# Decoder layer: the rounded halves of the next group's value weights made on ScalarE

**Profiler page.** One profiled execution on the slowest core, in us unless ns is written; L12 is line 12 of the kernel. 1 busy time (PEld: TensorE's weight loads), 2 busy tenths in 40 slices (PEclk: granted clock), 3 DMA queues, 4 the chain that ended last, 5 costly groups with the idle time before them and its releaser, 6 DMA issues.

```text
span 1060.8 us, 16675 instructions
## 1 busy us (share of the span) xinstructions
PE 1023.6 (96%) x5408; PEld 851.8 (80%) x5408; DVE 812.1 (77%) x2779; ACT 378.4 (36%) x1149; POOL 147.0 (14%) x127
## 2 busy tenths in 40 slices
PE   8998998889999999999999999999999999999896
PEld 7876676768888888888888888888888888888684
DVE  7338888887887788778877886887688768885767
ACT  3127777543333333233323333333333233333231
POOL 2602213422001100000000000000101010000000
PEclk9999999999999999999999999999999999999899
DMA  7101101111220112011201110121022102100002
GB/s 254 60 21 40 51 11 42 40 39 54 66 75 17 46 55 60 13 42 55 60 13 42 55 60 13 54 60 48 8 64 62 40 3 64 62 1 1 1 1 79
DMA packets 33028, 48.62 MB, mean 46 GB/s; under 512 B 5057, under 2 KB 12225, under 8 KB 32961
## 3 DMA queue, kind: packets, MB, share of 16 engines
q1 hardware_dynamic: 30096, 46.67, 14.4%
q10 hardware_dynamic: 2864, 1.22, 0.4%
HBM read 45.78 MB, written 2.10 MB: 45 GB/s over the span
## 4 chain that ended last, share of the span: by engine, by line
PE 72%; DVE 15%; ACT 8%; issue 3%; DMA 0%; SPq 0%; DVEq 0%; ACTq 0%
PE bank L979 21%; PE bank L980 20%; PE bank L981 20%; ACT sc L458 5%; PE bank L1201 5%; PE bank L1212 4%; DVE pt L848 4%; DVE sc L762 1%; ACT sc L528 1%; DVE r_q L878 1%; PE bank L987 1%; DVE r_q L784 1%; ACT kt L409 1%; DVE r_q L590 1%; DVE st L613 1%
## 5 line engine op out<-in xcount | busy, mean ns | idle before, releaser
L848 DVE STREAM_TRANSPOSE pt<-sc 32x128 f32<-32x128 f32 x1008 | 305.1, 303 | 15.0
L306 POOL TENSOR_TENSOR bm<-maskb,pb 128x512 f32<-128x512 bf16 x64 | 75.0, 1172 | 721.0 <-DVE nmx L829 696.9
L509 ACT COPY qt<-bank 128x512 f32<-128x512 f32 x64 | 37.6, 588 | 293.4 <-PE bank L981 293.4
L528 ACT ACTIVATE sc<-sc,nmx 128x128 f32<-128x128 f32 x256 | 99.8, 391 | 82.1 <-DVE nmx L829 82.1
L979 PE MATMUL bank<-r_q,r_c 128*128 128x512 f32 x256 | 105.5, 412 | 1.1 <-DVE r_q L590 0.5
L820 DVE TENSOR_TENSOR r_o<-bank,r_o 128x512 fp32r<-128x512 f32 x64 | 44.1, 690 | 80.4 <-ACT r_o L523 68.3
L979 PE MATMUL bank<-r_q,r_o 128*128 128x512 f32 x256 | 101.2, 395 | 4.4 <-DVE r_o L820 4.3
L979 PE MATMUL bank<-r_x,r_a 128*128 128x512 f32 x256 | 100.0, 391 | 1.5 <-ACT vals L435 0.8
L980 PE MATMUL bank<-r_q,r_o 128*128 128x512 f32 x256 | 100.6, 393 | 0.0
L981 PE MATMUL bank<-r_q,r_o 128*128 128x512 f32 x256 | 100.6, 393 | 0.0
L981 PE MATMUL bank<-r_q,r_c 128*128 128x512 f32 x256 | 100.3, 392 | 0.0
(11 more groups left out here) (162 smaller groups left out, 1878.8 us busy)
## 6 DMA issues: line engine op xcount, KB each, us to landing
ring<-in_xv SPq DMA_DIRECT2D x32, 256.0 KB, 2.7
ring<-in_xq SPq DMA_DIRECT2D x32, 256.0 KB, 2.9
ring<-in_xk SPq DMA_DIRECT2D x32, 256.0 KB, 2.7
ring<-in_xo SPq DMA_DIRECT2D x32, 256.0 KB, 2.9
ring<-in_ctx_t SPq DMA_DIRECT2D x8, 256.0 KB, 2.6
pb<-in_pos SPq DMA_DIRECT2D x32, 64.0 KB, 2.4
out_x<-acc SPq DMA_DIRECT2D x8, 256.0 KB, 2.0
vals<-in_conv_w SPq DMA_DIRECT2D x2, 768.0 KB, 8.8
```

The source lines that it names most:

```text
L306: nc.gpsimd.tensor_tensor(bm[:, q % 2, :, :], maskb[:, HB * n:HB * n + HB, :], pb[:, h, :].unsqueeze(1).broadcast_to((P, HB, P)), ALU.add)\
L509: nc.scalar.copy(qt[:], J0[:, :]).then_inc(xq_sb, 1)
L528: nc.scalar.activation(t, t, ACT.Exp, scale=-1.0, bias=nmx[:, 0, b:b + 1], accum_out=sums[:, 0, b:b + 1]).then_inc(xs_exp, 1)
L848: ins = nc.vector.transpose(pt[j * SQ:(j + 1) * SQ, 0, :].rearrange("p (b q) -> p b q", b=HB)[:, :, i * SQ:(i + 1) * SQ], scb[i * SQ:(i + ...
```

**Old kernel.**

| What | Value |
|---|---|
| Median of three runs | 1064.66 us (1063.52 to 1064.85) |
| Profiled execution, its own time | 1062.64 us |
| Span of the profile | 1060.8 us |
| PE (TensorE matmul) busy | 1023.6 us, 96% |
| DVE (VectorE) busy | 812.1 us, 77% |
| ACT (ScalarE) busy | 378.4 us, 36% |
| POOL (GpSimd) busy | 147.0 us, 14% |
| Chain that ended last | PE 72%, DVE 15%, ACT 8% |

**Computes.**

```python
def _L0_xattn_ref(hidden_states, key_value_states, attention_mask, position_bias, ln_weight, w_q, w_k, w_v, w_out):
    B, LQ, LK, D, H, DH = (2, 128, 128, 512, 32, 128)
    x = _rmsnorm(hidden_states, ln_weight)
    b, lq, _ = x.shape
    lk = key_value_states.shape[1]
    h_q = (x @ w_q.T).reshape(b, lq, H, DH)
    h_k = (key_value_states @ w_k.T).reshape(b, lk, H, DH)
    h_v = (key_value_states @ w_v.T).reshape(b, lk, H, DH)
    score = jnp.einsum('bqhd,bkhd->bhqk', h_q, h_k) + position_bias[None]
    m = attention_mask[:, None]
    score = jax.nn.softmax(jnp.where(m, score, -jnp.inf), axis=-1)
    score = jnp.where(m, score, 0.0)
    attn = jnp.einsum('bhqk,bkhd->bqhd', score, h_v).reshape(b, lq, H * DH)
    return hidden_states + attn @ w_out.T

# in reference(); x already holds the self-attention's result:
x = x + _L0_xattn_ref(_layernorm(x, axis=-1), ctx_4096, mask_BxSxS2_bk0, ...)
```

**Modification.** ScalarE makes the four rounded halves of the next group's value weights in its queue behind the evacuation of q = 3, waiting for the loads itself. VectorE keeps the four remainders at the head of its q = 4, each behind a wait for its rounded half. The other twelve weight tiles of a group stay as they were.

```diff
+            def values_next(g):
+
+                for s in range(GROUP):
+                    pos = G0 + PER_GROUP + SLOT["v"][s]
+                    act.wait_ge(w_ld[slot_of(pos)], 16 * (pos // RING + 1) + PER_GROUP // RING * 16 * g)
+                    nc.scalar.activation(group_item(SLOT["v"][s])[2], ring[:, slot_of(pos), :], ACT.Copy)\
+                        .then_inc(w_hi, 1)
+
             quarter(0, 0, False, True)
             first_quarters_split(*FIRST_SPLITS[0])
             for b in range(HB, B):
@@ -540,9 +548,13 @@
                 quarter(q, q, True, True)
                 if q < len(FIRST_SPLITS):
                     first_quarters_split(*FIRST_SPLITS[q])
+                if q == GROUP - 1:
+                    values_next(0)
             with act.Fori(1, GROUPS - 1) as g:
                 for q in range(1, 9):
                     quarter(8 * g + q, q, True, True)
+                    if q == GROUP - 1:
+                        values_next(g)
...
-                    dve.wait_ge(w_ld[slot_of(pos)], 16 * (pos // RING + 1) + PER_GROUP // RING * 16 * g)
-                    nc.vector.tensor_copy(hi, ring[:, slot_of(pos), :]).then_inc(w_hi, 1)
+                    if m != "v":
+                        dve.wait_ge(w_ld[slot_of(pos)], 16 * (pos // RING + 1) + PER_GROUP // RING * 16 * g)
+                        nc.vector.tensor_copy(hi, ring[:, slot_of(pos), :]).then_inc(w_hi, 1)
                     split_lo(pos, base, hi, low, D)
```

**Predicted.** The prediction took TensorE to bound the kernel where the change acts, except for one wait per group on VectorE's remainders. Removing 0.74 + 6 x 0.36 = 2.9 us from 1064.66 gave 1061.7 us, range 1060.7 to 1063.1.

**Effect.** New time over old: 0.9967, so close to no change.

The changed kernel takes 1060.60 us, the median of nine runs (1058.57 to 1062.29); the kernel before took 1064.11 us beside it. The ratio is 0.9967 with a 95% interval of 0.9958 to 0.9977, so 3.5 us less, between 2.4 and 4.5. The profiled execution took 1060.64 us, its span is 1058.7 us.

A forecast was written before the change was run, and what follows sets the result against it.

The forecast's parts named there:

- The main cause: At the group handover, TensorE's first product with new value weights waits for VectorE's last remainder: 0.74 us first group, 0.36 others.
- The whole wait should vanish, and no more than it: At the handover, four casts (1.7 us) leave VectorE's stretch, more than the 0.36 or 0.74 us lateness; then TensorE limits again.
- ScalarE's four copies fit into its idle time: Before the copy of qt ScalarE idles 4.85 us; four copies at 0.59 us, estimated 2.4 us, fit there.
- That the weight loads have landed by then: Ring loads have landed before ScalarE's copies, since VectorE starts its casts without a wait; no size given.
- The way to a slower kernel: A late load or long copy on ScalarE holds back qt, kt, scores: 0.5 us lost per group, about 1068 us; slower 0.04.
- the sum, 1064.66 - 2.9: Whole kernel: 1064.66 us less 0.74 + 6 x 0.36 = 2.9 us over seven groups gives 1061.7 us.
- the range around it: Whole kernel time after the change: 1060.7 to 1063.1 us around the forecast 1061.7 us.
- The six later handovers: In the groups after the first that prepare successors, TensorE's wait costs 0.36 us each, 6 x 0.36.

**What the prediction had right, and which term was mis-sized.**

In what follows a quarter is one head with four of the eight sequences. The handover quarter is the one of each group in which TensorE comes to the first product with the next group's value weights.

**The main cause, as forecast.** The kernel is faster because TensorE no longer waits, once per group, for the last remainder of the next group's value weights. That wait made the handover quarter 13.55 us in the first group and 13.17 to 13.21 in six others, against 12.81 for an ordinary one; now all seven last 12.80 to 12.81. That is 3.01 of the 3.17 us by which the stage from the second quarter of the first group to the fourth of the last got shorter. TensorE's weight loads waited for these remainders in seven groups before, 2.4 us in all, and in none now. When VectorE was given other work in its stretch of work in front of these products, so that the stretch lasted 4.38 us again (4.35 before, 2.50 changed), the kernel took 1063.64 us, a ratio of 0.9999 to the kernel before, with the rounded halves still made on ScalarE.

**"The whole wait should vanish, and no more than it": right.** With only one of the four casts moved to ScalarE the kernel took 1060.73 us against 1060.60 with four: six handovers were free with it, and the first kept about 0.3 us. Four casts per group added to VectorE one quarter earlier, in its idle time, left the time at 1061.04 us. Work that VectorE sheds elsewhere is worth nothing here. The Trainium skill (Perfetto Trace Analysis, Optimizing Scalar/DVE Operations) says that moving work from VectorE to ScalarE may make sense when VectorE is saturated. The rows add to it: VectorE was busy for 77% of the span, not saturated, and it paid because of one stretch of 4.35 us.

**"ScalarE's four copies fit into its idle time": right, but with a reason that did not reach.** They took 2.19 us where 2.4 were estimated, and 2.76 us of idle time were left. That the weight loads have landed by then was read from VectorE's start without a wait. VectorE started at 570.01 us in that group and ScalarE starts at 564.53, so the reading left 5.5 us open. It came out well: no idle time stands in front of any of the 28 copies.

**The way to a slower kernel did not happen.** It was that a copy finds its load not landed or runs much longer than 0.59 us, so that ScalarE's queue holds other work back, at 0.5 us per group. Neither occurred, and no run tests that price. A related loss was larger: with the four copies moved behind ScalarE's copy of the keys (kt) the kernel took 1082.96 us. TensorE waited 13.0 us in seven groups, and in five of them the lower clock behind the wait cost about 1.6 us more (3.7 us lost against 2.1 to 2.2).

**The step that was mis-sized is the sum, 1064.66 - 2.9, and the range around it.** Its mechanism held; two of its terms and one that it did not have were off, and the median of 1060.60 us lies 1.1 us below the forecast. About half of this is the starting level. The 1064.66 us were the median of three runs; the nine runs beside the changed kernel gave 1064.11, and later medians of the same kernel were 1064.46 and 1064.05 us. The six later handovers were all put at 0.36 us, from one of them; they were 0.36 to 0.40, so the seven gave 3.01 us and not 2.9. Another 0.16 us came from the other quarters, which the sum put at nothing and the traces do not tie to the change. Taken from 1064.11, the shorter stage of 3.17 us gives 1060.9 us. The lower end of the range, 1.0 us below the forecast, allowed too little for the level: the changed kernel's own runs spread from 1058.57 to 1062.29 us. The 0.3 us between 3.17 and the measured 3.5 (2.4 to 4.5) is within the interval, and its cause stays open.

**What was not seen: a profile pair can hide a third of such a gain.** The two profiled executions differ by only 2.0 us (1062.64 and 1060.64 us), because the changed one opened 1.10 us later: its second quarter began at 238.90 us, that of the kernel before at 237.80. Another execution of the unchanged kernel began it at 238.85 us, so this needs no effect of the change.

**What to carry to other kernels.**

Price a move between engines at the one wait that it shortens, and cap it there: here moving one cast of 0.43 us per group was worth nearly as much as moving four, and 28 casts added where VectorE idled cost nothing. Put the moved work where the receiving engine idles and its result is still early; behind the copy of kt the same four copies cost 22 us, since TensorE waited in each of seven groups and its clock fell behind five of the waits. For differences of 0.3%, count the same stage in both traces, quarter by quarter, rather than compare two spans.

**What the runs showed of the hardware.**

A VectorE cast of 128x512 whose result the next instruction reads held the queue for 0.45 us until that instruction started (573.21 to 573.66, kernel before). A cast of the same size and types, from another tile and with nothing waiting for it, held it for 0.34 us (570.96 to 571.30, the kernel with four casts added in front of the remainders). Per pair of cast and remainder this is 1.06 against 0.94 us. It made VectorE's stretch 3.85 us in place of 4.35, and the wait that four added casts were to bring back stayed away in six of seven groups.

With ScalarE's copies behind the copy of kt, a wait of TensorE of 1.84 us was followed by a granted clock of 0.57 in the mean of 4 us, most of it at the lower of the two levels of 1.2 and 2.4 GHz, and by products 0.42 to 0.43 us apart where they are 0.23 at full clock. In the first group of the same run a wait of 1.91 us was not followed by it; the clock behind it was 1.00 and the products stood 0.24 us apart:

```profile
269.29 0.50 PE L990 MATMUL bank<-r_q,r_c 128*128 128x512 f32 x1 [1.91 <-DVE r_q L600]
269.62 0.39 PE L991 MATMUL bank<-r_q,r_c 128*128 128x512 f32 x1
269.86 0.40 PE L992 MATMUL bank<-r_q,r_c 128*128 128x512 f32 x1
```

The lower clock also stands behind the uneven opening. The rows of 225 to 230 us, from the start of the first probability products on: the first execution of the kernel before, the changed kernel, and the second execution of the kernel before. The granted clock stands behind POOL's busy time:

```profile
225.00:230.00 5.00, 5.00 (x32) 4.44 (x31) 3.45 (x16) 3.16 (x12) 4.45 (x4) 1.00 0.00 0
225.00:230.00 5.00, 5.00 (x29) 4.66 (x28) 3.28 (x13) 2.80 (x9) 3.64 (x4) 0.80 0.00 0
225.00:230.00 5.00, 5.00 (x30) 4.61 (x29) 3.44 (x13) 2.99 (x10) 3.90 (x4) 0.84 0.00 0
```

The quarter that begins there lasts 12.72 us at 1.00, 13.41 at 0.80 and 13.19 at 0.84. In all three executions TensorE had waited 4.98 us for VectorE just before, and its clock from 220 to 225 us was 0.66, 0.52 and 0.50. The lower clock from 174 to 184 us, 0.65 and 0.67 in the changed kernel and 1.00 in the kernel before, does not explain the later opening: the second execution of the kernel before had 1.00 there too and opened as late. What makes one execution return to the full clock later than another is not shown.

ScalarE's copy of 128x512 from SBUF to SBUF took 0.625 us in the mean of 28, and four in a row 2.19 us. The row gives busy time in us, mean ns of one, and the idle time in front:

```profile
L540 ACT ACTIVATE r_q<-ring 128x512 fp32r<-128x512 f32 x28 | 15.4, 625 | 0.0
```

The Trainium skill (VectorE: DVE Perf Modes, the section on the TRN2 errata) gives 224 cycles and one per element of a partition at 1.2 GHz, by which an estimate is 0.613 us; the trace agrees with its 0.625 us.
